# No separate stage of choosing experts: the top two are picked in blocks of four tiles inside the norm and expert stages

## The chip, the cores and the metric

The kernel runs on one core of one Trainium2 chip. The metric is the device time of one execution in microseconds (us). Besides plain executions there is one profiled execution, and all rows below come from it.

## What is computed

A small early-fusion network on 128 images with 128 text tokens each (146 tokens of 64 features per item). After image tokens come: linear attention, a mixture of experts (6 experts, top 2), time mixing, softmax attention, and a second mixture of experts (8 experts with hidden size 170, top 2). The change touches the two mixtures. Cut to that:

```python
# first mixture (E=6)
rh = relu(norm(x) @ router_w1 + b1)
p  = softmax(rh @ router_w2 + b2)
top_w, top_i = top_k(p, 2)
w  = softmax(top_w)                      # weights of the two experts
x  = x + sum_over_top2(w * (relu(relu(xn@w1+b1)@w2+b2)@w3 + b3))
# second mixture (E=8): rms norm, softmax(xn @ router_w.T), top 2,
# weights divided by their sum, each expert w2(silu(w1 xn) * (w3 xn))
```

Both mixtures are computed densely: every expert runs on every token, and a gate (zero for all but two experts) multiplies the result.

## The kernel before

Activations lie as 128 partitions (two items side by side, 64 features each) by 9344 columns (`resid`, or `y` in the last part). The norm and expert stages cut the columns into 19 tiles (`NT`) of 492 columns (the last 488). Each engine has its own hand-written instruction stream per stage, and semaphores (`s["..."]`) tie them; a stage ends with a barrier. So the order of the work is written out by hand: within `norm_pass` each engine calls a `body(t, ...)` per tile, in which several tiles are at different steps.

- `norm_pass("n2", ..., router=1)`: TensorE centres tile t+2 (line L462), makes the mean of squares of tile t (L457) and the two router matmuls (L473, L483); ScalarE squares (L515), takes logarithm and exponential (L519, L528) and half of the router's relu (L537); VectorE multiplies (`normed`, L597), does the other relu half (L606) and copies the logits out (L583). Three banks of PSUM hold centred tiles, so the centring of a tile waits for the `normed` of three tiles earlier.
- `choose_experts("c0", ...)`: a chain on VectorE over the logits of all 19 tiles at once (123 partitions x 912 elements): maximum, subtract, exponential on ScalarE, sum, divide, best, one-hot, second best, one-hot, weights, gates. Each instruction waits for the one before it.
- `experts0`: first GpSimd copies the gates of a tile into `m_gf` (L1176), TensorE turns them (L1089), ScalarE copies them to `m_gt` (L1148); this runs for all 19 tiles ahead of the rest. Then 57 chunks (tile t, pair of experts c = 0, 1, 2): `first` (L1096), `second` (L1106), `third` of the chunk before (L1126), `spread` of the gates (L1113, matmul with `pick0`). For c = 0, `third` starts with the gated bias (L1121), and it waits for `added`, the four VectorE additions of the tile before into `resid` (L1201). VectorE also does `odd_out` (L1184) and `gated` (L1192), ScalarE `first_out` (L1153) and `even_out` (L1159).
- `norm_pass("n5", ..., router=2)`: an rms norm with a router. Per tile TensorE does L457, three filler matmuls (`keep_busy`, L402) and L492; VectorE does L597, an addition L610 and the copy of the logits L573.
- `choose_experts("c1", ...)`: the same chain over 123 x 1216 elements; SyncE loads the weights of the second mixture meanwhile, and ScalarE scales them (L1000, L1001).
- `experts1`: 19 x 11 = 209 chunks; each has L1254, L1259 (both up projections), L1269 (spread of the gates, bf16), L1279 (down projection) on TensorE, L1316 (silu) on ScalarE, L1353 and L1357 on VectorE. The gates are cut into three bf16 parts on GpSimd (L1327 to L1335) one tile ahead.

Of the kernel before, what the change touches and what calls it, by code (L numbers as in the profile page):

```python
# [54 lines left out]
def constants():  # L55
# [39 lines left out]
    c0 = np.arange(E0 * 128)[None, :]  # L95
    parts["pick0"] = ((r // D == c0 % 128 // D) & (r % D < 2 * E0) & (r % D % E0 == c0 // 128)).astype(np.float32)
# [48 lines left out]
def build(nc, ap, out, stop=99):  # L145
# [42 lines left out]
    with stack:  # L188
# [22 lines left out]
        b_e3 = sbuf(stack, "b_e3", [128, D])  # L211
        pick0 = sbuf(stack, "pick0", [128, E0, 128], F32R)
# [17 lines left out]
        with ExitStack() as ctx:  # L230
# [12 lines left out]
            raw_rt = sbuf(ctx, "raw_rt", [128, E1])  # L243
            spare = sbuf(ctx, "spare", [128, SPANS["pick1"][0] - keep_w])
# [17 lines left out]
            def load_small():  # L262
# [4 lines left out]
                for h in range(2):  # L267
# [8 lines left out]
                    for n in range(2):  # L276
                        small.append((b_e3[D * h + E0 * n:D * h + E0 * n + E0, :], ap["eb3"]))
# [20 lines left out]
            with nc.Block() as block:  # L298
# [10 lines left out]
                def _(pool):  # L309
# [4 lines left out]
                    nc.gpsimd.memset(b_e3[:, :], 0.0)  # L314
# [50 lines left out]
                def _(dve):  # L365
# [12 lines left out]
                    step(nc.vector.tensor_tensor(decay[:, T:T + REM], raw_decay[:, T:T + REM], table("causal")[:, T2:T2 + REM], ALU.mult))  # L378
                    n = step(nc.vector.tensor_scalar(unmix[:, :], mix[:, :], -1.0, 1.0, ALU.mult, ALU.add))
                    dve.wait_ge(prep, n)  # L380

# [23 lines left out]
        def norm_pass(tag, src, layer_norm=True, twice=None, keep=None, router=0, logits=None):  # L405
# [10 lines left out]
                        relued=1, odd_relued=1, scored=1, logits_out=1)  # L416
# [3 lines left out]
            logits_clear = plain(f"{tag}_logits_clear")  # L420

            with ExitStack() as ctx:
# [9 lines left out]
                if router == 1:  # L432
                    rh = sbuf(ctx, f"{tag}_rh", [128, 2, W])

# [11 lines left out]

                with nc.Block() as block:

# [54 lines left out]
                    def _(act):  # L503
# [4 lines left out]
                        def body(t, slot, stages):  # L508
# [24 lines left out]
                            if 3 in stages and group_done(t - 2):  # L533
# [4 lines left out]
                                                     bias=b_r1[D:D + h, :]).then_inc(s["odd_relued"].sem, 1)  # L538
                        straight(NT, body, LAST, first=-1, unroll=UNROLL)

                    @block.gpsimd
                    def _(pool):
                        if router == 1:
                            nc.gpsimd.memset(rh[:, :, :], 0.0).then_inc(ones_set, 1)
                        if router:
                            nc.gpsimd.memset(logits[:, :, :], 0.0).then_inc(logits_clear, 1)
# [12 lines left out]
                    def _(dve):  # L559
# [4 lines left out]

                        def body(t, slot, stages):
                            u = slot % 2
                            if LAST in stages and router == 2:
# [5 lines left out]
                                nc.vector.tensor_copy(dst, got).then_inc(s["logits_out"].sem, 1)  # L573
                            if LAST in stages and group_done(t + 1 - LAST):
# [10 lines left out]
                                last.then_inc(s["logits_out"].sem, 1)  # L585
                            if -1 in stages and twice is not None:
# [24 lines left out]
                        straight(NT, body, LAST, first=-1, unroll=UNROLL)  # L611

# [334 lines left out]
        def choose_experts(tag, logits, E, gates, weights=None):  # L947

            N = NT * 8
            made = plain(f"{tag}_chosen")
            exp_done = plain(f"{tag}_exp_done")
            gap_made = plain(f"{tag}_gap_made")

            with ExitStack() as ctx:
                prob = logits
                one = sbuf(ctx, f"{tag}_one", [GROUP, N, E])
                two = sbuf(ctx, f"{tag}_two", [GROUP, N, E])
                if weights:  # L960
                    raw_pick = sbuf(ctx, f"{tag}_raw_pick", [128, CH1 * 128])
                top = sbuf(ctx, f"{tag}_top", [GROUP, 6, N])

                def spread(row):
                    return top[:, row, :].unsqueeze(2).broadcast_to([GROUP, N, E])

                rank = table("rank")[0:GROUP, 0:E].unsqueeze(1).broadcast_to([GROUP, N, E])
                BEST, SECOND, GAP, W1, W2, TMP = range(6)

                loaded, scaled = plain(f"{tag}_loaded"), plain(f"{tag}_scaled")  # L970
                w2_in = plain(f"{tag}_w2_in")

                with nc.Block() as block:

                    @block.sync
# [1018 lines left out]
```

## Time and profile before

| what | us |
|---|---|
| median of three executions | 2429.13 (2428.89 to 2431.74) |
| the profiled execution, its own time | 2432.72 |
| its span on the core | 2430.9 |
| n2, from the first matmul to the last logits | 59.42 |
| choosing c0 | 27.31 |
| gates of all tiles, start of experts0 | 15.76 |
| experts0, the 57 chunks | 236.80 |
| n5 | 46.94 |
| choosing c1 | 31.45 |
| start of experts1 | 5.38 |
| experts1 | 650.35 |

The profiled execution takes 1.8 us more than its span, and 3.6 us more than the median. TensorE is busy for 2175.7 us, 89% of the span, VectorE for 72%, ScalarE for 51%, GpSimd for 10%. A row of the timeline gives start, duration, engine, line, operation, what is written and read, the shape, and in brackets how long the engine had been idle and what ended that. Consecutive matmuls overlap, so the distance between starts says what one costs, not its duration.

### The profile page before, as it was taken

How to read it: one execution, taken by the hardware profiler on the slowest of the kernel's cores; microseconds unless marked ns; L12 is line 12 of the kernel's file. 1: busy time of each engine (PE TensorE's matmuls, PEld its weight loads, DVE VectorE, ACT ScalarE, POOL GpSimd, SP SyncE). 2: the span in 40 equal slices, each digit the busy share in tenths (PEclk: the TensorE clock that was granted, in tenths of full speed). 3: DMA queues.
4: the chain of work that ended last, by engine and by line, in shares of the span. 5: the costliest groups of instructions: out<-in, count | busy, mean ns of one | idle time of the engine just before them, and what ended most of it. 6: DMA issues, size and time to landing. Idle time of an engine off the chain costs nothing. (4 is left out here: it accounts for less than half of the span.)

```text
span 2430.9 us, 52492 instructions
## 1 busy us (share of the span) xinstructions
PE 2175.7 (89%) x21541; PEld 1131.0 (47%) x21541; DVE 1742.2 (72%) x2144; ACT 1245.1 (51%) x2341; POOL 240.8 (10%) x341
## 2 busy tenths in 40 slices
PE   4899999999987699988878999998679999999999
PEld 2466666666653322236635666666523333333332
DVE  0377777777755466649986888884777777777777
ACT  1655555555545344464365888886623333333332
POOL 0011111111110000001131111110000000000000
PEclk8899999999998799999999999998889999999999
DMA  8000000000000000000000000000100000000000
GB/s 264 7 2 2 2 2 2 2 2 2 2 2 1 1 1 1 1 0 3 3 1 1 2 2 2 2 2 1 41 1 9 9 9 5 9 9 9 9 5 13
DMA packets 10253, 26.96 MB, mean 11 GB/s; under 512 B 4896, under 2 KB 7968, under 8 KB 8992
## 3 DMA queue, kind: packets, MB, share of 16 engines
q1 hardware_dynamic: 5328, 16.46, 1.9%
q10 hardware_dynamic: 4688, 7.15, 1.2%
q8 instruction: 173, 2.83, 0.5%
q14 instruction: 64, 0.52, 0.1%
HBM read 18.81 MB, written 4.78 MB: 10 GB/s over the span
## 5 line engine op out<-in xcount | busy, mean ns | idle before, releaser
L1316 ACT ACTIVATE e_silu<-banks 128x984 f32<-128x984 f32 (+3 forms) x209 | 207.0, 991 | 426.2 <-PE banks L1254 422.6
L1353 DVE TENSOR_TENSOR e_prod<-banks,e_silu 128x984 f32<-128x984 f32 (+3 forms) x209 | 247.0, 1182 | 139.9 <-ACT e_silu L1316 129.5
L882 DVE TENSOR_TENSOR a_sc<-banks,const 128x1168 f32<-128x1168 f32 x128 | 175.5, 1371 | 149.5 <-PE banks L710 149.3
L1357 DVE TENSOR_TENSOR e_hg<-banks,e_prod 128x984 f32<-128x984 f32 (+3 forms) x209 | 247.0, 1182 | 7.2
L1254 PE MATMUL banks<-normed,e_w 64*128 64x492 f32 (+2 forms) x836 | 228.8, 624 | 0.0
L1279 PE MATMUL banks<-e_hg,e_w 128*64 128x492 f32 (+2 forms) x836 | 218.3, 601 | 0.9 <-DVE e_hg L1357 0.9
L1259 PE MATMUL banks<-normed,e_w 64*128 64x492 f32 (+2 forms) x836 | 208.2, 575 | 0.4 <-DVE e_prod L1353 0.3
L1746 ACT ACTIVATE s_pr<-s_pr,s_mx 128x128 f32<-128x128 f32 x512 | 156.6, 393 | 19.4 <-DVE s_mx L1807 19.4
L723 PE MATMUL banks<-a_sc,a_xt 128*64 128x292 f32 x1024 | 154.1, 421 | 0.8 <-ACT a_gs L823 0.8
L867 POOL TENSOR_TENSOR a_qn<-a_q,a_di 128x584 f32<-128x584 f32 x64 | 91.6, 1430 | 493.4 <-ACT a_di L817 493.4
L806 ACT ACTIVATE a_relu<-banks 128x584 f32<-128x584 f32 x128 | 84.1, 657 | 105.9 <-PE banks L679 102.9
L823 ACT COPY a_gs<-banks 128x584 f32<-128x584 f32 x128 | 83.8, 655 | 95.5 <-PE banks L728 95.5
L1254 PEld LDWEIGHTS banks<-normed,e_w 64*128 64x128 f32 (+1 forms) x836 | 61.8, 182 | 150.1 <-issue 149.4
L1153 ACT ACTIVATE m_h<-banks,b_e 128x984 f32<-128x984 f32 (+1 forms) x57 | 61.6, 1081 | 130.2 <-PE banks L1096 130.2
L1259 PEld LDWEIGHTS banks<-normed,e_w 64*128 64x128 f32 (+1 forms) x836 | 79.5, 184 | 94.6 <-issue 50.9
L457 PE MATMUL banks<-n_sq,const 128*128 128x492 f32 (+1 forms) x190 | 103.8, 630 | 16.6 <-POOL n_sq L554 11.9
L597 DVE TENSOR_TENSOR normed<-banks,n_rstd 128x492 f32<-128x492 f32 (+1 forms) x57 | 38.2, 671 | 97.0 <-ACT n_rstd L528 97.0
L706 PE MATMUL banks<-a_qn,a_k 32*128 32x146 f32 x2048 | 99.7, 308 | 5.6 <-POOL a_qn L867 5.0
L462 PE MATMUL banks<-resid,const 128*128 128x492 f32 (+1 forms) x152 | 82.9, 635 | 24.2 <-PEq L179 20.9
L694 PE MATMUL banks<-a_qk,const 128*128 128x292 f32 x256 | 78.1, 428 | 27.3 <-ACT a_xt L810 26.8
L902 DVE TENSOR_TENSOR_SCAN a_ksum<-a_restart,a_k 128x584 f32<-128x584 f32 x64 | 100.2, 1566 | 0.1
L1192 DVE TENSOR_TENSOR m_hg<-banks,m_h 128x984 f32<-128x984 f32 (+1 forms) x57 | 67.4, 1182 | 43.1 <-PE banks L1113 42.5
(242 smaller groups left out, 4137.7 us busy)
## 6 DMA issues: line engine op xcount, KB each, us to landing
image<-in_x SPq DMA_DIRECT2D x4, 2048.0 KB, 16.7
out_h<-resid SPq DMA_DIRECT2D x18, 246.0 KB, 2.0
resid<-in_txt ACTq DMA_DIRECT2D x1, 4096.0 KB, 19.1
e_w<-in_w SPq DMA_DIRECT2D x4, 340.0 KB, 5.5
w_tok<-in_wtok SPq DMA_DIRECT2D x2, 400.0 KB, 4.9
spare<-in_const ACTq DMA_DIRECT2D x1, 713.0 KB
c_raw_pick<-in_const SPq DMA_DIRECT2D x1, 704.0 KB, 7.8
const<-in_const ACTq DMA_DIRECT2D x1, 701.0 KB
```

The source lines that it names most:

```text
L457: nc.tensor.matmul(bank[SUM[u]][:, 0:wide(t)], table("mean"), sq[:, u, 0:wide(t)], start=True, stop=True).then_inc(s["summed"].sem, 1)
L706: nc.tensor.matmul(bank[SCB + r][:, b * T:b * T + T], k[head(r), u, c, b, p * T:p * T + 128], qn[head(r), u, c, b, p * T:p * T + T], start ...
L723: nc.tensor.matmul(bank[GB_ + b][half(hh), 0:W], xt[:, u, 0, p, half(b)], sc[:, ring, hh:4:2, b * T:b * T + T], start=True, stop=False, sk ...
L882: nc.vector.tensor_tensor(sc[:, ring, :, :], psum[:, SCB:SCB + 4, 0:W], table("causal")[:, 0:W].unsqueeze(1).broadcast_to([128, 4, W]), AL ...
L902: nc.vector.tensor_tensor_scan(ksum[:, c, :, :].rearrange("p b w -> p (b w)"), restart[:, :], k[:, S % 2, c, :, :].rearrange("p b w -> p ( ...
L1254: mm = nc.tensor.matmul(bank[AB + b][0:n, 0:w], w1[half(b), 128 * c:128 * c + n], xn[half(b), span(t)], start=True, stop=True)
L1259: mm = nc.tensor.matmul(bank[BB + b][0:n, 0:w], w3[half(b), 128 * c:128 * c + n], xn[half(b), span(t)], start=True, stop=True)
L1279: mm = nc.tensor.matmul(bank[OUTB[t % 2]][half(b), 0:w], w2[0:n, c, :], hg[0:n, q, b, 0:w], start=(c == 0), stop=(c == CH1 - 1))
L1316: nc.scalar.activation(silu[0:n, :, 0:w], psum[0:n, AB:AB + 2, 0:w], ACT.Silu).then_inc(s["silu"].sem, 1)
L1353: nc.vector.tensor_tensor(prod[0:n, :, 0:w], psum[0:n, BB:BB + 2, 0:w], silu[0:n, :, 0:w], ALU.mult).then_inc(s["product"].sem, 1)
L1357: nc.vector.tensor_tensor(hg[0:n, at % RING, :, 0:w], psum[0:n, SPB:SPB + 2, 0:w], prod[0:n, :, 0:w], ALU.mult).then_inc(s["gated"].sem, 1)
L1746: last = nc.scalar.activation(pr[:, p, h, b, :], pr[:, p, h, b, :], ACT.Exp, bias=mx[:, p, h, b:b + 1])
```

## The change

1. `choose_experts` is gone. A class `Choice` makes the gates in five blocks of four tiles (the last of three), in 19 steps each; `choice.step(dve, k, n)` is step n of block k, one VectorE instruction of 123 x 192 elements (123 x 256 in the second mixture), five of them of 32 elements. A table PICKS places them: in n2 three steps a tile in tiles t = 9 to 12, 15, 16 and 17 to 20, and one in 13 and 21; in experts0 two a chunk; in n5 two a tile in t = 7 to 16; in experts1 one a chunk, in 76 of the first 86.
2. `norm_pass` does the maximum, the subtraction, the exponential (ScalarE) and the sum per tile (n5) or per pair of tiles (n2). The loading and scaling of the weights moves into n5.
3. `experts0` makes the gates of tile t+1 inside tile t: GpSimd cuts them into three bf16 parts, TensorE turns them into bank `SPB` (`gate_rows`), ScalarE copies them (`gate_out`). The spread and the bias use bf16: two matmuls of 64 rows for the spread, six for the bias.
4. Of the additions at a tile's end VectorE keeps the two even halves; ScalarE copies the two odd ones out of PSUM (`odd_halves`), and GpSimd adds them to `resid` (`odd_add`).

```diff
+        class Choice:
+            TILES, OPS = 4, 19
+            def step(self, dve, k, n):
+                dve.wait_ge(self.chosen, self.OPS * k + n)
+                if n in (0, 6):
+                    ins = nc.vector.tensor_reduce(best if n == 0 else second, p, AX.X, ALU.max)
```

In `norm_pass`, ScalarE, at the end of `body(t)`:

```diff
+                            if routed_done(t + 1 - LAST) and t + 1 - LAST >= BATCH:
+                                exp((t + 1 - LAST) // BATCH - 1)
+                            if weights and t in (6, 8):
+                                act.wait_ge(loaded, 80)
+                                w = weights[(t - 6) // 2]
+                                nc.scalar.activation(w[:, :], w[:, :], ACT.Copy, scale=ln2[:, :]).then_inc(weights_scaled, 1)
```

In `norm_pass`, VectorE: the first lines stand at the start of `body(t)`, ahead of `normed(t)`:

```diff
+                                nc.vector.tensor_tensor(routed(m), routed(m), routed_max(m), ALU.subtract).then_inc(s["shifted"].sem, 1)
+                                if m > 0:
+                                    total(m - 1)
+                            if router:
+                                for k, n in PICKS[router].get(t, ()):
+                                    choice.step(dve, k, n)
...
+                        def total(m):
+                            dve.wait_ge(s["exped"].sem, s["exped"].at(m))
```

In `experts0`, TensorE:

```diff
+                            rows_out = t + 1 if c > 0 and t + 1 < NT else t
+                            pe.wait_ge(s["gate_out"].sem, s["gate_out"].at(rows_out))
...
-                                pe.wait_ge(s["added"].sem, s["added"].at(t - 1))
+                                pe.wait_ge(s["even_added"].sem, s["even_added"].at(t - 1, 1))
+                                pe.wait_ge(s["odd_copied"].sem, s["odd_copied"].at(t - 1, 1))
...
-                        for t in range(NT):
-                            gate_rows(t)
-                        pe.wait_ge(s["gate_out"].sem, s["gate_out"].at(NT - 1))
+                        gate_rows(0)
...
+                            if at < ALL - CH and at % CH == 1:
+                                gate_rows(at // CH + 1)
```

In `experts0`, ScalarE and then GpSimd:

```diff
+                        def odd_halves(t):
+                            act.wait_ge(s["summed"].sem, s["summed"].at(t, CH - 1))
+                            act.wait_ge(s["added"].sem, s["added"].at(t - 1))
+                            for b in range(2):
+                                nc.scalar.copy(odd[half(b), 0:wide(t)], bank[OUTB + b][half(1), 0:wide(t)]).then_inc(s["odd_copied"].sem, 1)
...
+                        def odd_add(t):
+                            pool.wait_ge(s["odd_copied"].sem, s["odd_copied"].at(t, 1))
+                            pool.wait_ge(s["even_added"].sem, s["even_added"].at(t, 1))
+                            nc.gpsimd.tensor_tensor(resid[:, span(t)], resid[:, span(t)], odd[:, 0:wide(t)],
+                                                    ALU.add).then_inc(s["added"].sem, 1)
```

In experts0, TensorE's stream from the bias of one tile on reads so before (L1121 bias, L1126 `third`, L1113 `spread`, L1096 `first`, L1106 `second`):

```order
L1121 MATMUL banks<-m_gt,b_e 64x492 x2
L1126 MATMUL banks<-m_hg,w_e 64x492 x4
L1113 MATMUL banks<-m_gt,pick 128x492 x2
L1096 MATMUL banks<-normed,w_e 128x492 x2
L1106 MATMUL banks<-m_h,w_e 64x492 x4
```

and so after, in the second chunk of a tile (L1189 `second`, L1172 the turn of the next tile's gates, L1208 bias, L1213 `third`, L1198 `spread`):

```order
L1189 MATMUL banks<-m_h,w_e 64x492 x4
L1172 MATMUL banks<-const,m_gf 128x123 x4
L1208 MATMUL banks<-m_gt,b_e 64x492 x6
L1213 MATMUL banks<-m_hg,w_e 64x492 x4
L1198 MATMUL banks<-m_gt,pick 128x492 x2
```

Four turns of gates now stand ahead of the bias in each tile, and the bias has six matmuls for two.

In n2, VectorE's stream at an odd tile reads so after the change (L665 logits, L670 maximum, L672 subtraction, L635 and L637 the sum of the pair before and its reciprocal, L1083 to L1087 three steps, L691 `normed`, L700 the relu); before, L583 twice, L597 and L606 were all of it:

```order
L665 TENSOR_TENSOR logits<-banks,b_r 123x4x2x6
L665 TENSOR_TENSOR logits<-banks,b_r 123x4x2x6
L670 TENSOR_REDUCE n_mx<-logits 123x16
L672 TENSOR_TENSOR logits<-logits,n_mx 123x96
L635 TENSOR_REDUCE c_total<-logits 123x16
L637 RECIPROCAL c_inverse<-c_total 123x16
L1083 TENSOR_REDUCE c_top<-logits 123x32
L1085 TENSOR_TENSOR c_two<-logits,c_top 123x192
L1087 TENSOR_TENSOR c_two<-c_two,const 123x192
L691 TENSOR_TENSOR normed<-banks,n_rstd 128x492
L700 TENSOR_SCALAR n_rh<-banks,b_r 64x492
```

Seven instructions have moved ahead of `normed` there, and one of them, L635, waits for ScalarE's exponential.

## Rows read from the trace of the kernel before

**Rows 1.** Busy time by stage, from-to in us; then length, engines, PEclk, DMA

```profile
716.61:776.03 59.42, 56.64 (x232) 24.40 (x232) 22.01 (x48) 41.46 (x68) 0.74 (x1) 0.95 0.00 1
776.03:803.34 27.31, 0.00 (x0) 0.00 (x0) 24.74 (x25) 2.58 (x3) 0.00 (x0) 0.52 0.00 0
803.34:819.10 15.76, 11.56 (x76) 9.98 (x76) 0.00 (x0) 10.04 (x19) 6.01 (x20) 0.75 0.01 2
819.10:1055.90 236.80, 224.16 (x1330) 65.28 (x1330) 158.00 (x190) 95.73 (x114) 0.00 (x0) 0.99 0.00 1
1696.78:1743.72 46.94, 44.45 (x247) 34.23 (x247) 26.44 (x57) 35.25 (x58) 1.11 (x1) 0.96 0.00 1
1743.72:1775.17 31.45, 0.00 (x0) 0.00 (x0) 29.01 (x24) 6.50 (x5) 0.00 (x0) 0.55 0.31 78
1775.17:1780.55 5.38, 1.02 (x5) 0.71 (x5) 0.00 (x0) 0.00 (x0) 2.01 (x7) 0.50 0.03 6
1780.55:2430.90 650.35, 645.68 (x2999) 210.79 (x2998) 505.08 (x437) 217.15 (x229) 26.68 (x108) 1.00 0.02 8
```

**Rows 2.** Timeline of choosing c0: sizes and durations

```profile
777.48 1.11 DVE L1015 TENSOR_TENSOR logits<-logits,c_top 123x912 f32<-123x912 f32 x1
...
795.65 0.32 DVE L1038 TENSOR_TENSOR c_top<-c_top 123x152 f32<-123x152 f32 x1
...
796.00 0.33 ACT L996 ACTIVATE c_top<-c_top 123x152 f32<-123x152 f32 x1 [16.41 <-DVE c_top L1038]
```

**Rows 3.** Timeline of n2 at an odd tile, three engines

```profile
740.61 0.67 DVE L597 TENSOR_TENSOR normed<-banks,n_rstd 128x492 f32<-128x492 f32 x1 [1.31 <-ACT n_rstd L528]
...
741.24 0.67 ACT L537 ACTIVATE n_rh<-banks,b_r 64x492 f32<-64x492 f32 x1 [0.67 <-PE banks L473]
...
742.03 0.99 PE L462 MATMUL banks<-resid,const 128*128 128x492 f32 x2
```

**Rows 4.** Timeline of n5 and of the scaling in c1

```profile
1708.49 0.67 DVE L597 TENSOR_TENSOR normed<-y,n_rstd 128x492 f32<-128x492 f32 x1 [0.83 <-ACT n_rstd L528]
...
1709.66 0.22 DVE L573 COPY late<-banks 123x64 f32<-123x64 f32 x1
...
1710.70 0.67 DVE L597 TENSOR_TENSOR normed<-y,n_rstd 128x492 f32<-128x492 f32 x1 [0.82 <-ACT n_rstd L528]
...
1754.27 2.75 ACT L1000 ACTIVATE e_w<-e_w,ln 128x1360 f32<-128x1360 f32 x2 [6.11 <-DMA c_raw_pick<-in_const]
```

**Rows 5.** Timeline of experts0 around the end of a tile, and the next such end

```profile
872.53 0.71 PE L1113 MATMUL banks<-m_gt,pick 128*128 128x492 f32 x2
872.67 2.73 DVE L1201 TENSOR_TENSOR resid<-banks,resid 64x492 f32<-64x492 f32 x4
873.18 1.09 PE L1096 MATMUL banks<-normed,w_e 64*128 64x492 f32 x4
874.20 1.05 PE L1106 MATMUL banks<-m_h,w_e 64*64 64x492 f32 x8
875.46 1.04 PE L1121 MATMUL banks<-m_gt,b_e 64*64 64x492 f32 x4 [0.20 <-DVE resid L1201]
876.67 1.05 PE L1126 MATMUL banks<-m_hg,w_e 64*64 64x492 f32 x8 [0.17 <-DVE m_hg L1192]
...
884.75 2.73 DVE L1201 TENSOR_TENSOR resid<-banks,resid 64x492 f32<-64x492 f32 x4
```

**Rows 6.** Timeline of experts1: a bf16 spread, a product, an addition

```profile
1906.77 0.37 PE L1269 MATMUL banks<-e_gt,e_pick 64*128 64x492 bf16 x2
...
1907.18 1.18 DVE L1353 TENSOR_TENSOR e_prod<-banks,e_silu 128x984 f32<-128x984 f32 x1 [0.63 <-ACT e_silu L1316]
...
1930.70 0.66 DVE L1344 TENSOR_TENSOR resid<-banks,resid 128x492 f32<-128x492 f32 x1
```

**Rows 7.** Timeline of n4: GpSimd and VectorE, both reading SBUF

```profile
1242.73 1.37 POOL L554 TENSOR_TENSOR n_sq<-n_cent 128x492 f32<-128x492 f32 x1 [1.76 <-DVE n_cent L589]
1243.16 1.47 DVE L601 TENSOR_TENSOR normed<-n_cent,n_rms 128x492 f32<-128x492 f32 x1
```

More of the change, by code:

```diff
@@ L403, in keep_busy, with norm_pass @@
                                  start=True, stop=True)
-        def norm_pass(tag, src, layer_norm=True, twice=None, keep=None, router=0, logits=None):
+        def norm_pass(tag, src, layer_norm=True, twice=None, keep=None, router=0, logits=None, choice=None, weights=None):
             W = WIDE
@@ L611, in _ @@
                         straight(NT, body, LAST, first=-1, unroll=UNROLL)
+                        if router:
+                            total((NT - 1) // BATCH)
         def linear_attention(xn):
@@ L1061, in experts0 @@
+        def experts0(xn, gates, choice):
             CH = E0 // 2
             LAG = 1
-            s = signals(gate_fixed=1, gate_rows=1, gate_out=1, h1=CH, h1_out=CH, h2=CH, h2_even=CH, h2_odd=CH,
-                        spread=CH, gated=CH, summed=CH, even_added=1, added=1)
+            s = signals(gate_part=4, gate_fixed=1, gate_rows=1, gate_out=1, h1=CH, h1_out=CH, h2=CH, h2_even=CH, h2_odd=CH,
+                        spread=CH, gated=CH, summed=CH, odd_copied=2, even_added=2, added=1)
@@ new lines, in twice @@
+                            def twice(values):
+                                return values.unsqueeze(2).broadcast_to([GROUP, 4, 2, 2, E0])
+                            nc.gpsimd.tensor_copy(part[:, 0, :, :, :], g).then_inc(s["gate_part"].sem, 1)
+                            pool.wait_ge(s["gate_part"].sem, s["gate_part"].at(t, 0))
+                            nc.gpsimd.tensor_copy(third_of(0), twice(part[:, 0, :, :, :]))
+                            nc.gpsimd.tensor_tensor(left[:, :, :, :], g, part[:, 0, :, :, :], ALU.subtract).then_inc(s["gate_part"].sem, 1)
@@ L1180, in _ @@
+                            pool.wait_ge(s["gate_part"].sem, s["gate_part"].at(t, 3))
+                            pool.sem_inc(s["gate_fixed"].sem, 1)
+                        for t in range(NT - 3, NT):
+                            odd_add(t)
                     @block.vector
@@ L1208, in _, with experts1 @@
                             if t > 0 and c == 0:
-                                add(t - 1)
+                                add(t - 1, 0)
                             gated(t, c, at % 2)
-                        add(NT - 1)
-        def experts1(xn, gates, weights):
+                            if t > 0 and c == 0:
+                                add(t - 1, 1)
+                            for k, n in PICKS.get(at, ()):
+                                choice.step(dve, k, n)
+                        for b in range(2):
+                            add(NT - 1, b)
+        def experts1(xn, gates, weights, choice):
             s = signals(gate_part=4, gate_fixed=1, gate_rows=1, gate_out=1, gate_up=CH1, value_up=CH1, silu=CH1, product=CH1, spread=CH1,
@@ L1360, in _ @@
                                 add(t - 1)
+                            if 0 <= (at - 1) % 22 < choice.OPS and 0 < at <= 22 * (choice.BLOCKS - 1):
+                                choice.step(dve, (at - 1) // 22 + 1, (at - 1) % 22)
                         add(NT - 1)
```

361 lines of the change are left out of this document (220 added, 141 removed).

## Prediction, made before the changed kernel was timed

> **What bounds the kernel now.** I read the busy time by stage first [rows 1]. Look at TensorE's column and at the granted clock. In experts1 TensorE is busy 645.7 of 650.35 us at full clock: that stage is TensorE's. In experts0 it is busy 224.2 of 236.80, in n2 56.6 of 59.42, in n5 44.5 of 46.94. In the two stages of choosing it does nothing: 27.31 and 31.45 us, with VectorE busy for 24.7 and 29.0. Between c0 and experts0 lie 15.76 us in which the gates of all tiles are turned (11.56 us of TensorE), and before experts1 5.38 us. So 43.1 us stand between n2 and experts0, and 36.8 between n5 and experts1, and during most of them one engine works. Then come the timelines of the places where the removed work goes: n2 [rows 3], n5 [rows 4], a tile's end in experts0 [rows 5], a chunk of experts1 [rows 6].
>
> **Part 1, removed.** The choosing of c0 and the turning ahead: −43.1. What remains in their place is a start like that of experts1, 5.38 us from the end of choosing to the first expert matmul with the same three-part cut of one tile's gates [rows 1]; experts0 clears a buffer twice as large, so I take 6.0. Choosing c1 goes whole, −31.45, and its 5.38 stay. In the rows both starts have a granted clock of about half (0.50 and 0.75); both remain starts, so I count no gain of clock.
>
> **Part 2, what a step costs.** 912 elements took 1.11 us, 152 took 0.32 [rows 2]: 1.04 ns an element over 0.16 us. A step of 192 elements is then 0.36 us, one of 256 is 0.43, one of 32 is 0.20, and with the gap of about 0.04 between chained instructions 0.40, 0.47 and 0.24.
>
> **Part 3, n2 grows.** The steps would hide if only VectorE's occupation counted: it is busy 22.0 of 59.4 us [rows 1]. But at each odd tile from t = 7 on, `total` stands ahead of `normed`, and it waits for an exponential that ScalarE has queued behind its router relu. Before, `normed` starts at 740.61, the relu at 741.24, and the centring that needs `normed` at 742.03, 0.75 us after `normed` ended [rows 3]. After: the relu ends at 741.9, the exponential of 96 elements (no row; between 0 and 0.67, and near the 0.33 of 152 elements [rows 2]) at 742.2, sum and reciprocal take 0.6 (742.85), three steps 1.2 (744.05), `normed` 0.67 (744.7). The centring comes at 744.8, 2.75 us later. Without steps it is 1.55, with one 1.95. TensorE's next pair of tiles hangs on that centring, and so do the next relu and exponential, so I count it as lost each time: t = 7 1.55, t = 9, 11, 15, 17 2.75 each, t = 13 1.95, in all 14.5. In the tail VectorE has about ten instructions of the four sums and ten steps more with less beside them: +4, an estimate. n2: +18.5. Bounds: 7 if the idle time takes the waits up, and 22.
>
> **Part 4, n5 grows.** The period is 2.21 us (1708.49 to 1710.70), of which VectorE uses 1.17 for `normed` and the addition and 0.22 for the copy [rows 4]. Copy becomes maximum, subtraction and sum (0.26 + 0.26 + 0.20), so 1.9 a tile, and 2.8 with two steps. The loop over ScalarE's exponentials, sum, steps, `normed`, router matmul and next mean is as long, so I take 2.95 for the ten tiles with steps: +7.4. The two scalings (2.75 together [rows 4]) and the cast of the picks, of the size of one of them, 1.4 more, stand in ScalarE's queue ahead of the next tile's square; some 0.7 us of slack a tile covers part: +2.5. Eight tiles without steps +0.1 each, and the tail +1.3. n5: +12. Bounds 7 and 17.
>
> **Part 5, experts0.** Per tile of 12.08 us (872.67 to 884.75) [rows 5]. The spread: two matmuls took 0.71 together, in bf16 with 64 rows 0.37 [rows 6], three times: −1.0. The bias: it would follow `second` 0.9 us after 874.20, at 875.1; it waits for the fourth addition until 875.46, and `third` waits until 876.67 for the product that VectorE could only start after the additions. Bias and waits take 1.6 of the 2.5 us between 874.20 and 876.67, of which the bias alone would be 0.9. After the change the product stands behind one addition (0.68) and ends near 873.2 + 0.4 + 1.18 = 874.8, the second even half 0.7 later at 875.5. By then TensorE has done `second` (875.1 on the old scale, less 0.3) and the turn of the next gates, 11.56/19 = 0.6 us, so the bias starts at 875.4 or so: the wait of 0.7 is gone and 0.6 of turning has taken its place. Six bf16 bias matmuls in pairs are three passes where four half-passes in pairs took 1.04: 0.9, no change. ScalarE copies the odd halves (no row of that shape; its relu of 64 x 492 takes 0.67 [rows 3]) by 874, in time, and `gate_out` falls under bias and `third`. Sum −1.0 − 0.7 + 0.6 = −1.1 a tile, of which I take −1.05: −20 over 19. Bounds: 0 if another wait takes the place, and −28.
>
> **Part 6, experts1.** A step of 0.47 falls in VectorE's idle 0.63 ahead of each product [rows 6]; TensorE hides it, and if it did not, 76 steps would cost up to 36 us. In one chunk of each tile the addition of 0.66 [rows 6] has used that gap already: seven such, 0.3 each: +2.
>
> **Other edits.** Two more small DMA issues at the start, smaller constants, four more semaphores a stage, bf16 filler matmuls: 0, bounds ±1.5, hidden under the load of the text and the barriers. A colder first tile of experts0: +0.5.
>
> **Sum.** −43.1 + 6.0 + 18.5 = −18.6; experts0 −20 + 0.5 = −19.5; −31.45 + 12 = −19.4; experts1 +2. Total −55.5. The profiled execution took 2432.7, so 2377.2; it lies 3.6 over the median of 2429.1, which becomes 2373.6. Predicted: 2373.5.
>
> **The rivals.** *A, the forecast*: the order of waits in the norm stages costs 30 us of the 74.6 set free, 2362 to 2385, chance 0.52. *B, the norm stages hide the steps*: only occupation counts, n2 +7, n5 +8: 15.5 less, 2358. For it: VectorE is idle more than half of n2. Against it: the wait on the relu in program order. 0.18. *C, experts0 keeps its 12.1 us*: the spread at c = 1 waits for `gate_out`, or `third` for ScalarE's odd copies (its chunk already has 1.08 and 0.67 us to do); +20, 2393. 0.13. *D, a lock between GpSimd and VectorE*: in n4 a VectorE product with both inputs in SBUF took 1.47 us where it started 0.43 after a GpSimd product of 1.37; a product of that form alone takes 0.67 [rows 4], so it stood still until GpSimd was done [rows 7]. `odd_add` is such a product and is released by the even half right ahead of the choosing steps. A step may stand for up to 1.37, and the next `odd_out` with it. If 0.8 of it comes through in the eleven or so tiles with steps there: +9, 2382. 0.10. The Trainium skill ("SBUF — State Buffer", "Who interferes with whom") says that a VectorE instruction with two SBUF inputs contends with a GpSimd instruction that reads SBUF, and that whoever issues first holds the ports for the whole instruction; the trace of n4 agrees. *E, the steps in experts1 come through*: +34, 2407. 0.04. *F, slower than before*: `gated` of each chunk of experts0 loses its cover, since VectorE's queue holds a step ahead of `odd_out` and `third` waits for the product; 0.37 + 0.2 + 1.18 = 1.75 us in each of 57 chunks is +100, 2473. It decides from a tile of about 15 us on, against 12.08 now, with VectorE at 158 of 236.8 us busy [rows 1] against it. 0.03.
>
> **How the numbers follow.** A, C, D and B to its lower end lie in 2350 to 2394; left out are the far side of B and of C, E and F, about 0.2. Within 0.2% (4.9 us) is about what cannot be told from no change. All cases but F and a mishap of unknown kind end faster: 0.96, same 0.01, slower 0.03.
>
> **What would show it.** The gap without TensorE between n2 and experts0 near 6 us, between n5 and experts1 near 5.4. n2 about 78 us long, with `normed` at odd tiles released by ScalarE's exponential, and n5 about 59. Tiles of experts0 11.0 us apart. Experts1 within 3 us of 650. It would be wrong if n2 stays near 66 (B), if experts0 stays at 237 (C), or if VectorE's steps there last over 1 us (D).

## The result, and the profile after

The changed kernel took 2356.44 us (median of 4 runs, 2354.92 to 2356.93), the kernel before 2430.43 us beside it (4 runs, 2428.89 to 2433.44). The ratio is 0.9693, 95% interval 0.9676 to 0.9710: 74.0 us less, where the prediction had 55.5 less (2373.5) and a range of 2350 to 2394. Sign and range held; the sum behind them is off by 18.5, and that has several causes of both signs. The time came out nearest to rival B's 2358.

The stages of the changed kernel come first, as in [rows 1]: from-to in us, length, busy time of TensorE, its weight loads, VectorE, ScalarE, GpSimd, granted clock. They are n2, its handover to experts0, experts0, the softmax attention, n5, its handover, experts1.

```profile
716.99:798.48 81.49, 63.29 (x232) 27.30 (x232) 39.87 (x120) 44.08 (x79) 0.74 (x1) 0.85 0.00 1
798.48:804.43 5.95, 1.02 (x5) 0.70 (x5) 0.00 (x1) 1.28 (x1) 3.26 (x11) 0.50 0.00 1
804.43:1006.29 201.86, 196.67 (x1441) 64.97 (x1440) 153.71 (x215) 125.94 (x175) 49.55 (x123) 0.98 0.00 1
1242.25:1644.44 402.19, 359.62 (x5363) 243.58 (x5363) 329.81 (x480) 321.66 (x897) 47.17 (x37) 0.99 0.01 2
1644.44:1698.93 54.49, 47.63 (x247) 29.56 (x247) 39.45 (x114) 41.78 (x80) 1.11 (x1) 0.94 0.19 46
1698.93:1703.71 4.78, 1.01 (x4) 0.70 (x4) 0.00 (x1) 0.00 (x0) 2.01 (x7) 0.50 0.00 0
1703.71:2354.20 650.49, 646.38 (x2999) 211.21 (x2998) 524.26 (x513) 217.16 (x229) 27.16 (x108) 1.00 0.02 8
```

The softmax attention of the kernel before, which the prediction did not look at:

```profile
1289.85:1696.78 406.93, 366.02 (x5363) 257.02 (x5363) 329.82 (x480) 321.88 (x897) 47.24 (x37) 0.98 0.01 2
```

Set against [rows 1] these account for the difference of the two profiled executions, 2430.9 − 2354.2 = 76.7 us of span:

| stage | predicted | profile |
|---|---|---|
| n2 | +18.5 | +22.1 |
| c0 and turning gone, one start in their place | −37.1 | −37.1 |
| experts0 | −19.5 | −34.9 |
| softmax attention | 0 | −4.7 |
| n5 | +12 | +7.5 |
| c1 gone, start stays | −31.5 | −32.1 |
| experts1 | +2 | +0.1 |
| the rest (start, handovers, time mixing, n3, n4) | 0 | +2.4 |

n2. Three engines around one odd tile, the place of [rows 3] (start, duration; in brackets the idle time and what ended it):

```profile
737.65 0.26 DVE L672 TENSOR_TENSOR logits<-logits,n_mx 123x96 f32<-123x96 f32 x1
...
746.03 0.67 ACT L583 ACTIVATE n_rh<-banks,b_r 64x492 f32<-64x492 f32 x1 [0.50 <-PE banks L519]
746.72 0.28 ACT L598 ACTIVATE logits<-logits 123x96 f32<-123x96 f32 x1
747.04 0.25 DVE L635 TENSOR_REDUCE c_total<-logits 123x16 f32<-123x96 f32 x1 [2.83 <-ACT logits L598]
747.32 0.25 DVE L637 RECIPROCAL c_inverse<-c_total 123x16 f32<-123x16 f32 x1
747.61 0.35 DVE L1083 TENSOR_REDUCE c_top<-logits 123x32 f32<-123x192 f32 x1
748.67 0.66 DVE L691 TENSOR_TENSOR normed<-banks,n_rstd 128x492 f32<-128x492 f32 x1
749.38 1.61 PE L508 MATMUL banks<-resid,const 128*128 128x492 f32 x2 [2.40 <-DVE normed L691]
```

VectorE stands still for 2.83 us ahead of the sum. The logits that the exponential reads were ready at 737.91 (first row), and ScalarE did nothing for 0.50 us ahead of its relu; yet it gives the exponential only behind that relu, at 746.72. Then come sum, reciprocal and three steps, then `normed`, and TensorE has waited 2.40 us. Its centring took 1.61 us for the pair instead of 0.99: from 749.8 to about 756.7 the granted clock is 0.50, and again from 777.1 to 780.5 and from 784 to the end of n2. In the kernel before it was 0.50 in the first 6 us of n2 alone. That cost was in no term.

experts0. TensorE through one turn around a tile's end, for [rows 5]; and, from another tile, GpSimd and VectorE:

```profile
852.43 0.38 PE L1198 MATMUL banks<-m_gt,pick 64*128 64x492 bf16 x2
852.65 0.99 PE L1179 MATMUL banks<-normed,w_e 64*128 64x492 f32 x4
853.57 1.05 PE L1189 MATMUL banks<-m_h,w_e 64*64 64x492 f32 x8
854.56 0.64 PE L1172 MATMUL banks<-const,m_gf 123*128 123x123 f32 x4
855.13 0.60 PE L1208 MATMUL banks<-m_gt,b_e 64*64 64x492 bf16 x4
...
855.77 0.99 PE L1213 MATMUL banks<-m_hg,w_e 64*64 64x492 f32 x6
856.69 0.38 PE L1198 MATMUL banks<-m_gt,pick 64*128 64x492 bf16 x2
```

```profile
824.40 1.33 POOL L1280 TENSOR_TENSOR resid<-resid,m_odd 128x492 f32<-128x492 f32 x1 [17.15 <-DVE resid L1329]
824.68 1.27 DVE L1123 TENSOR_TENSOR gates<-c_one,c_two 123x192 f32<-123x192 f32 x1
```

Starts, not durations, are to be read here: from the spread to `first` 0.22 us (before 0.65), from `first` to `second` 0.92 (before 1.02). Even halves of consecutive tiles start at 842.41 and 852.57, 10.16 apart, where the prediction had 11.0. The second fence shows the lock of rival D: a step that otherwise takes 0.36 us took 1.27, ending 0.22 after GpSimd's `odd_add`. Seven steps of the stage lasted 1.1 to 1.3 us in this way. They cost nothing that the profile shows: tiles with such a step are 10.16 to 10.18 us apart (the first 10.42), and TensorE waits for VectorE's product only twice, both times in the last 6 us of the stage, where there are no steps (us in total, times, longest):

```profile
PE banks L1213 <- DVE m_hg L1324: 1.9, 2, 1.4
```

### The profile page after: what moved, and what is told of

Same layout as the page of the kernel before. It is cut to its first block and busy times, and to the rows that moved or that the text cites. A ratio compares the mean times of both kernels' runs of the same rounds, so it can differ in the third digit from the quotient of the medians.

```text
span 2354.2 us, 53162 instructions
## 1 busy us (share of the span) xinstructions
PE 2140.2 (91%) x21579; PEld 1098.4 (47%) x21579; DVE 1734.5 (74%) x2329; ACT 1266.2 (54%) x2409; POOL 289.2 (12%) x455
## 3 DMA queue, kind: packets, MB, share of 16 engines
HBM read 18.62 MB, written 4.78 MB: 10 GB/s over the span
## 5 line engine op out<-in xcount | busy, mean ns | idle before, releaser
L775 PE MATMUL banks<-normed,w_kq 64*128 64x292 f32 x512 | 98.2, 460 | 0.3 <-ACT a_xt L906 0.2
L1241 ACT ACTIVATE m_h<-banks,b_e 128x984 f32<-128x984 f32 (+1 forms) x57 | 61.7, 1082 | 65.3 <-PE banks L1179 64.9
L691 DVE TENSOR_TENSOR normed<-banks,n_rstd 128x492 f32<-128x492 f32 (+1 forms) x57 | 38.1, 668 | 78.2 <-ACT n_rstd L574 77.8
```

## Experiments

All are edits of the changed kernel (2356.4) unless said otherwise; ratios are to the kernel before, run on the same chip. Lengths of n2 are from ScalarE's loading of its table to the last sum: 60.4 before the change, 82.5 after.

### 1. Sum and steps behind `normed` in n2

```diff
-                                if m > 0:
+                                if m > 0 and not LATE:
                                     total(m - 1)
-                            if router:
+                            if router and not LATE:
                                 for k, n in PICKS[router].get(t, ()):
...
+                            if router and LATE:
+                                r = t + 1 - LAST
+                                if LAST in stages and routed_done(r) and r // BATCH > 0:
+                                    total(r // BATCH - 1)
+                                for k, n in PICKS[router].get(t, ()):
...
+                                    choice.step(dve, k, n)
```

> Edit: in the router's norm stage n2 alone, VectorE issues the sum over the exponentials, its reciprocal and the choosing steps of a turn at the turn's end, behind normed and the router relu, where the changed kernel issues them ahead of both. The same instructions run. Changed kernel: n2 81.5 us (716.99 to 798.48), total 2356. Theory W (normed at odd tiles waits for ScalarE's exponential behind the router relu, and then for the steps): normed is released by rstd again, n2 falls to 66 to 70 us, total 2342 to 2345. Rival O (VectorE's own work is what lengthens n2): n2 stays at 78 or more, total 2353 to 2357. Rival C (the granted clock of 0.50 from 750 to 757 and in the tail is what costs): n2 falls only by the 4 us of that dip, to 77, and only if the clock holds.

Measured 2338.63 us, ratio 0.9615 (0.9595 to 0.9636); n2 67.1.

```profile
743.75 0.67 DVE L693 TENSOR_TENSOR normed<-banks,n_rstd 128x492 f32<-128x492 f32 x1 [0.56 <-ACT n_rstd L574]
745.57 0.25 DVE L637 TENSOR_REDUCE c_total<-logits 123x16 f32<-123x96 f32 x1 [0.28 <-ACT logits L598]
747.38 0.67 DVE L693 TENSOR_TENSOR normed<-banks,n_rstd 128x492 f32<-128x492 f32 x1
```

`normed` is released by `n_rstd` again, the sum waits 0.28 instead of 2.83. The same instructions run, so VectorE's own work (rival O) is not what lengthened n2: their order gave back 15.4 of the 22.1 us. Nor is it the granted clock by itself (rival C), which would have left 77.

### 2. The exponential ahead of the relu in n2

```diff
+                            if router == 1 and group_done(t + 1 - LAST) and t + 1 - LAST >= BATCH:
+                                exp((t + 1 - LAST) // BATCH - 1)
                             if 0 in stages and twice is None:
                                 act.wait_ge(s["summed"].sem, s["summed"].at(t - 1))
...
-                            if routed_done(t + 1 - LAST) and t + 1 - LAST >= BATCH:
+                            if router == 2 and routed_done(t + 1 - LAST) and t + 1 - LAST >= BATCH:
                                 exp((t + 1 - LAST) // BATCH - 1)
```

> Edit: in n2 alone, ScalarE issues the exponential of the logits at the head of a turn, ahead of square, logarithm and the router relu, where the changed kernel has it behind them. VectorE's order stays: sum, reciprocal and steps ahead of normed. Changed kernel: VectorE idle 2.4 to 4.9 us ahead of the sum at each odd tile, n2 81.5. Theory W in its narrow form (the exponential's place behind the relu is the wait): the idle time ahead of the sum shrinks to under 1 us, the steps' 1.2 to 1.8 us ahead of normed stay, n2 69 to 73, total 2344 to 2348. Rival S (the steps ahead of normed do it, whatever the exponential does): the sum no longer waits, yet n2 stays above 77, total 2352 or more.

Measured 2335.80 us, ratio 0.9609 (0.9591 to 0.9627), the fastest with run 7; n2 65.4.

```profile
740.01 0.27 ACT L600 ACTIVATE logits<-logits 123x96 f32<-123x96 f32 x1
741.53 0.25 DVE L637 TENSOR_REDUCE c_total<-logits 123x16 f32<-123x96 f32 x1
742.98 0.67 ACT L585 ACTIVATE n_rh<-banks,b_r 64x492 f32<-64x492 f32 x1 [0.67 <-PE banks L519]
743.16 0.66 DVE L693 TENSOR_TENSOR normed<-banks,n_rstd 128x492 f32<-128x492 f32 x1
```

VectorE's order is untouched, and its idle time ahead of the sum is gone. (The 1.7 us between this n2 and run 1's are of the size of what the clock did at its start, 0.50 for about 7 us in run 1 and for 2.5 us here.) Moving one exponential of 0.28 us gave 17.1 us of n2, more than I expected (69 to 73 was the forecast): the wait was the whole of it, and sum and steps ahead of `normed` mostly fit into time in which it would have waited for `n_rstd` anyway. Of the 20.6 us in total 3 lie ahead of n2, where nothing was changed; executions vary by that much.

### 12. Both

> Edit: in n2 both, the exponential at the head of ScalarE's turn (2336 alone) and VectorE's sum and steps at the end of a turn (2339 alone). If both waits were separate and both on the path, n2 falls below 64 us (65.3 and 67.1 alone, 60.4 before the change, from table load to last sum), total 2331 to 2335. Rival: with the exponential early there is nothing left to take, and steps behind normed delay the next logits: n2 65 to 67, total 2335 to 2339.

The edit is that of 1 and 2 together. Measured 2338.44 us, ratio 0.9623 (0.9609 to 0.9638); n2 64.9, 0.5 us less than in run 2. The rival holds: one wait, and either edit takes it away.

### 3. Fillers of four bytes

```diff
+        filler = sbuf(stack, "filler", [128, 3 * 128], F32R)
...
-                nc.tensor.matmul(bank[n][:, 0:3 * 128], pick0[:, 0, :], pick0[:, 0:3, :].rearrange("p e m -> p (e m)"),
+                nc.tensor.matmul(bank[n][:, 0:3 * 128], filler[:, 0:128], filler[:, :],
```

> Edit: the changed kernel with the matmuls that only keep TensorE busy (259 of them) reading a four-byte table again, as before the change. Nothing else differs, but for one copy of 384 columns on VectorE at the start. Theory F (the bf16 fillers are shorter and gave 4.7 us in the softmax attention, which went from 406.9 to 402.2 us, and perhaps more elsewhere): softmax attention 406 to 407.5, total 2360 to 2363. Rival: the attention's gain came from elsewhere (clock, another start): it stays within 1 us of 402.2 and the total within 2 us of 2356.

Measured 2364.84 us, ratio 0.9716 (0.9693 to 0.9739), but one of the four executions took 2356.11, what the changed kernel takes. That one has no trace; its mean granted clock was 0.979, against 0.973 to 0.974 in the other three. In the profiled execution the softmax attention is back at 408.2 us. Ten us near its end, in the changed kernel, in this one, and in the kernel before:

```profile
1620.00:1630.00 10.00, 7.72 (x90) 5.86 (x92) 5.23 (x7) 8.26 (x23) 0.00 (x0) 1.00 0.01 2
```

```profile
1625.00:1635.00 10.00, 9.15 (x81) 8.63 (x74) 3.17 (x5) 6.28 (x17) 0.00 (x0) 0.63 0.01 2
```

```profile
1668.00:1678.00 10.00, 8.50 (x72) 7.07 (x71) 4.25 (x5) 7.05 (x23) 0.00 (x0) 0.50 0.00 0
```

The granted clock (third number from the end) stays at 1.00 in the first and falls in the others.

### 8. The kernel before, with bf16 fillers

The edit is that of run 3 on the kernel before, with a bf16 tile.

> Edit: the kernel before the change, with its 259 filler matmuls reading a bf16 table; nothing else differs. Theory F (four-byte fillers are followed by a fall of the granted clock to 0.50 near the end of the softmax attention, bf16 ones not): softmax attention 402 to 403 instead of 406.9, its last 28 us at full clock, total 5 us under before. Rival (the fall is chance): attention 406 to 408 and the total within 3 us of before.

Measured 2428.50 us over 10 runs against 2430.40, ratio 0.9986 (0.9975 to 0.9996). The attention takes 403.3 us instead of 406.9, yet the clock falls here too:

```profile
1662.60:1672.60 10.00, 8.45 (x102) 5.87 (x103) 4.72 (x6) 7.13 (x23) 0.00 (x0) 0.54 0.01 2
```

So the part of my theory that ties the type to the fall of the clock is wrong: the fall comes with either, also in the bf16 fillers of run 5, where the attention takes 404.2 us. Among executions with the fall the type is worth 3 to 5 us of the attention (four bytes 406.9 and 408.2, bf16 403.3 and 404.2); bf16 without the fall takes 402.2 (402.1 in run 4). Four bytes without it was not traced. By the medians of all executions the type gave this kernel only 1.9 us, and the fast execution of run 3 took no longer than the changed kernel, so the size of its effect is not settled. What makes the fall come stays open.

### 4. experts0 in four bytes

```diff
-        b_e3 = sbuf(stack, "b_e3", [128, 3, D], BF16)
-        pick0 = sbuf(stack, "pick0", [128, E0 // 2, 128], BF16)
+        b_e3 = sbuf(stack, "b_e3", [128, 3, D], F32R)
+        pick0 = sbuf(stack, "pick0", [128, E0 // 2, 128], F32R)
...
-                gt = sbuf(ctx, "m_gt", [128, 2, WIDE], BF16)
+                gt = sbuf(ctx, "m_gt", [128, 2, WIDE], F32R)
```

> Edit: the changed kernel with spread table, turned gates and the three-part bias of experts0 in four bytes instead of bf16; 64 rows, six bias matmuls and everything else stay, and the fillers stay bf16. Changed kernel: from one spread to the next matmul 0.22 us, from first to second 0.92, a tile 10.2 us; before the change 0.65, 1.02 and 12.08. Theory D (the type gives it): spread 0.65 to the next matmul, first 1.02, bias 0.3 to 0.6 longer, a tile 11.9 or so, total 2385 to 2390. Theory H (the halved rows, two matmuls beside each other, give it): spread 0.33, first 1.0, bias as before, a tile 10.6 to 10.9, total 2363 to 2370. Rival: neither is on the path (waits for VectorE set the tile): 10.2 and 2356.

Measured 2363.68 us, ratio 0.9725 (0.9706 to 0.9745); a tile 10.71 us.

```profile
853.42 0.49 PE L1200 MATMUL banks<-m_gt,pick 64*128 64x492 f32 x2
853.75 0.99 PE L1181 MATMUL banks<-normed,w_e 64*128 64x492 f32 x4
854.67 1.05 PE L1191 MATMUL banks<-m_h,w_e 64*64 64x492 f32 x8
856.23 0.89 PE L1210 MATMUL banks<-m_gt,b_e 64*64 64x492 f32 x6
857.04 1.06 PE L1215 MATMUL banks<-m_hg,w_e 64*64 64x492 f32 x8
```

Theory H: from spread to `first` 0.33 us, against 0.65 with 128 rows and 0.22 in bf16. Halving the rows gives 0.32 of the 0.43 us, the type 0.11. And `first` to `second` is 0.92 in four bytes as well, so the type did not take the 0.10 that it lost. The halved rows are what is left, but no run shows them by themselves.

### 5. The odd halves back on VectorE

```diff
-                                add(t - 1, 0)
-                            gated(t, c, at % 2)
-                            if t > 0 and c == 0:
-                                add(t - 1, 1)
+                                add(t - 1, 0)      # even and odd half of each
+                                add(t - 1, 1)
+                            gated(t, c, at % 2)
```

> Edit: in experts0 of the changed kernel the odd halves go back to VectorE: all four additions of a tile stand between odd_out and gated of the next tile's first chunk, GpSimd's odd_add and ScalarE's copies are gone. Changed kernel: tile 10.16 us, TensorE waits 1.9 us in the whole stage, steps there last up to 1.27 us. Theory B (moving the odd halves took the waits of bias and third off the path): VectorE's two more additions of 0.66 stand ahead of gated, TensorE waits for gated again, 1.0 to 1.8 us a tile, tile 11.2 to 12.0, total 2374 to 2391. Rival N (TensorE alone bounds the tile and has slack to give): tile 10.2 to 10.5, total 2356 to 2363. In both, if the lock between GpSimd and VectorE is what stretched the steps, no step of 192 elements lasts over 0.45 us.

Measured 2414.20 us, ratio 0.9927 (0.9904 to 0.9949): 58 us slower, far outside what either theory gave. Of 17 tiles 13 take 13.9 to 14.2 us and four 12.3 to 12.4. One tile end of the 13.9, and the wait of a tile of 12.3:

```profile
905.27 0.67 DVE L1326 TENSOR_TENSOR resid<-banks,resid 64x492 f32<-64x492 f32 x1
905.98 1.18 DVE L1317 TENSOR_TENSOR m_hg<-banks,m_h 128x984 f32<-128x984 f32 x1
907.08 0.35 DVE L1091 TENSOR_TENSOR c_two<-c_two,c_top 123x192 f32<-123x192 f32 x1
907.31 1.02 PE L1172 MATMUL banks<-const,m_gf 123*128 123x123 f32 x4 [2.08 <-DVE m_hg L1317]
908.26 1.03 PE L1207 MATMUL banks<-m_gt,b_e 64*64 64x492 bf16 x4
```

```profile
826.75 0.61 PE L1172 MATMUL banks<-const,m_gf 123*128 123x123 f32 x4 [2.08 <-DVE m_hg L1317]
```

The direction is theory B's, the size is not. Two things were missing from it. The turn of the next gates, which the change put ahead of the bias, waits for `gated` itself, so the bias that used to run under that wait [rows 5] now stands behind it. That alone gives the tile of 12.3, just above theory B's 12.0. And in 13 of the 17 tiles the granted clock falls to 0.50 for some 3 us after the same wait of 2.1 us: in the first fence the turn takes 1.02 us instead of 0.64 and the bias 1.03 instead of 0.60, where in the other four tiles nothing changes (turn 0.61). The stage has a granted clock of 0.90. Worked out from these tiles, the wait cost about 36 us (17 times 2.1) and the clock about 21 (13 times 1.6). Steps are back at 0.35 us, which is what the lock predicts once GpSimd adds nothing. Runs 9 and 10 take this apart.

### 9. Two additions ahead of `gated`, two behind

The edit is that of run 5, but `add(t - 1, 1)` stands behind `gated` again.

> Edit: the four additions of a tile on VectorE as in the run of odd halves on VectorE (2414 us), but two stand ahead of gated and two behind it; there all four stood ahead. GpSimd still adds nothing. Theory Q (what cost 58 us there was the place ahead of gated: turn and third of the first chunk both wait for it, and nothing covers them): gated starts 1.4 us earlier, TensorE's wait for it falls from 2.1 us a tile to under 1, but bias now waits for the last addition, a tile 11.2 to 12.6, total 2375 to 2400. Rival V (VectorE's load as such): two more additions a tile still stand in its queue, total stays at 2410 or more.

Measured 2383.39 us, ratio 0.9812 (0.9795 to 0.9828); a tile 11.64 us. VectorE's load is the same as in run 5, so the 31 us between them are place, not load. About 11 of them are the tile itself, 11.64 instead of 12.3; the rest is the clock, which stays at 1.00 from tile to tile here. The other 27 against the changed kernel are two waits of 0.7 a tile (us in total, times, longest, over 16 tiles):

```profile
PE banks L1207 <- DVE resid L1326: 11.2, 16, 0.7
PE banks L1172 <- DVE m_hg L1317: 11.1, 16, 0.8
```

### 10. The four additions as in 5, the turn behind bias and `third`

```diff
-                            if at < ALL - CH and at % CH == 1:
-                                gate_rows(at // CH + 1)
                             if at >= LAG:
                                 third(*divmod(at - LAG, CH), (at - LAG) % 2)
+                            if at < ALL - CH and at % CH == 1:
+                                gate_rows(at // CH + 1)
```

> Edit: all four additions on VectorE ahead of gated (2414 us as it was), and the turning of the next tile's gates behind bias and third of the first chunk instead of ahead of them. Theory T (the turn waits for gated, and in TensorE's order it holds back the bias matmuls that used to cover that wait): bias runs under the wait, which shrinks from 2.1 us to 1.3 or so, and gate_out is uncovered for 0.6 to 0.9: tile 12.4 to 13.2, total 2380 to 2402. Rival: the place of the turn does not matter, 2410 or more, or the uncovered gate_out costs as much as it gives.

Measured 2395.39 us, ratio 0.9858 (0.9843 to 0.9873); a tile 12.45. TensorE's waits over 15 tiles:

```profile
PE banks L1207 <- DVE resid L1326: 11.9, 15, 0.9
PE banks L1198 <- ACT m_gt L1235: 11.3, 15, 0.8
PE banks L1212 <- DVE m_hg L1317: 5.7, 14, 0.4
```

The 19 us that come back lie in the range of theory T, but the tile is 12.45 where run 5 had 12.3 at full clock: at full clock the uncovered `gate_out`, 0.75 us a tile, costs as much as the covered bias gives, as the rival said. What comes back is the clock. The one wait of 2.1 us has become three of at most 0.9, and the granted clock is 1.00 in every tile.

### 11. The turn late, with the exponential early

The edit is that of run 10's loop, on the kernel of run 2 (2335.8).

> Edit: the changed kernel with the early exponential in n2 (2336), and in experts0 the turn of the gates behind bias and third. Step of the prediction: gate_out falls under bias and third. If that cover matters, the spread of the next chunk now waits for ScalarE's copy of 0.57 and two handovers, 0.8 to 1.2 us in each of 18 tiles: 2350 to 2358. Rival (gate_out is hidden wherever the turn stands): 2334 to 2338.

Measured 2358.79 us, ratio 0.9709 (0.9695 to 0.9724): +23. A tile takes 11.49 us, and TensorE waits for both (17 tiles):

```profile
PE banks L1200 <- ACT m_gt L1238: 12.8, 17, 0.8
PE banks L1210 <- DVE resid L1331: 8.1, 17, 0.7
```

The prediction's step that `gate_out` falls under bias and `third` is shown: without that cover it costs 0.75 a tile. The second line I had not expected: the turn also fills the time in which the bias would wait for the even half.

### 6. Sum and steps behind `normed` in n5

The edit is that of run 1, for n5.

> Edit: in the router's norm stage n5 alone, sum and choosing steps stand at a turn's end, behind normed and the addition. Changed kernel: n5 54.5 us (1644.44 to 1698.93), tiles 2.70 us apart where two steps go in, 2.18 where none does; before the change 2.21 and 46.9. Theory W (steps ahead of normed lengthen the loop): tiles with steps 2.2 to 2.4 us apart, n5 50 to 52, total 2351 to 2354. Rival A (ScalarE with exponential, two scalings and the cast is what lengthens n5): n5 53.5 or more, total 2355 to 2358.

Measured 2357.46 us, ratio 0.9692 (0.9672 to 0.9711): no change, so theory W is wrong for n5. Two tiles of this run:

```profile
1677.21 0.67 DVE L693 TENSOR_TENSOR normed<-y,n_rstd 128x492 f32<-128x492 f32 x1
1678.38 0.21 DVE L635 TENSOR_REDUCE c_total<-late 123x8 f32<-123x64 f32 x1
1679.93 0.67 DVE L693 TENSOR_TENSOR normed<-y,n_rstd 128x492 f32<-128x492 f32 x1
```

They are 2.72 us apart, as in the changed kernel (1673.65 to 1676.35, 2.70), and no row of VectorE between them has idle time. Here it is VectorE's occupation that sets the tile, in whatever order; the rival named ScalarE, which is wrong as well for these tiles.

### 7. The early exponential, with run 6

> Edit: both, the exponential at the head of a turn in n2 and sum and steps at a turn's end in n5. If the two add up: n2 65.4, n5 50 to 52, total 2331 to 2334 against 2336 for the first alone. Rival: what n5 gains is lost to the start of the last stage, or n5 gains nothing: 2335 to 2337.

The edit is 2 and 6 together. Measured 2334.61 us, ratio 0.9602 (0.9581 to 0.9622), no difference from run 2 that could be told. It is the fastest that was run, 22 us under the changed kernel; what does it is the place of the exponential.

## Why the prediction was right, and where it was wrong

**What bounds the kernel, and Part 1.** The two gaps were read rightly: 5.95 us from n2 to experts0 (6.0 forecast) and 4.78 from n5 to experts1 (5.4). The −43.1 + 6.0 and −31.45 hold within 0.6 us. "About half" was loose for the clock of both starts, though: in [rows 1] it is 0.75 while the gates are turned, and the one start that took that place ran at 0.50.

**Part 2, the steps.** Forecast 0.36, 0.43 and 0.20 us for 192, 256 and 32 elements; they took 0.36, 0.42 and 0.19; the reciprocal of 32 elements took 0.35.

**Part 3, n2.** The mechanism was right: the sum waits for an exponential that stands behind the relu, at each odd tile from t = 7, and runs 1 and 2 show that this wait is the price. Rival B's time, 2358, came out nearly, but not its cause: n2 took 81.5, not 66. The size was low, +18.5 against +22.1. Missing was the clock: after a wait of 2.4 us TensorE ran at 1.2 GHz for 7 us, it did so again in the tail, and one odd tile had an idle time of 4.9 us ahead of the sum instead of 2.8. The Trainium skill ("PSUM — Partial Sum Buffer", "Engine vs sequencer instructions") says that ScalarE's and VectorE's queues are strictly first in, first out. The trace agrees: an exponential of 0.28 us, ready at 737.91, came behind the relu at 746.72, though ScalarE had nothing to do for 0.50 us ahead of the relu.

**Part 4, n5.** +12 forecast, +7.5 measured. The failed step is "the loop over ScalarE's exponentials ... is as long, so I take 2.95". The tiles with steps are 2.6 us apart on average (1668.24 to 1691.62, nine intervals), where the sum of VectorE's occupation had been 2.8 in the same paragraph: 2.70 to 2.83 where both steps have 256 elements, and 2.26 to 2.48 where small ones of 32 stand, which the sum had counted as full. Run 6 shows that occupation rules and the order does not matter. The start, where the clock is at half until 1654 (for 7 us, against 3 before the change), took some 2 us that were not in the sum.

**Part 5, experts0.** The largest miss: −1.05 a tile forecast, −1.92 measured, −34.9 instead of −19.5 over the stage. Three terms were low by about 0.3 each. The first is the spread's −1.0. I subtracted durations, 0.71 and 0.37, of instructions that overlap in the array; what the path feels is the distance to the next start, 0.65 and 0.22, three times: −1.3. The Trainium skill ("TensorE: Matmul & The Clock Gate", "Back-to-back issue gap") has an isolated gap of N/2.4 + 2.5 ns at full clock, 208 ns for 492 columns as an estimate, while its "Single matmul latency" holds a constant besides; the trace agrees, with 0.22 between starts and 0.38 of duration for the two spread matmuls of 64 rows, which ran beside each other: in four bytes two of 64 rows took half the time of two of 128 (run 4). Next, `first` to `second` shrank by 0.10 in each chunk, −0.3, which no term had. Last, from `second`'s start to the next spread, around turn, bias and `third`, the sum had −0.7 + 0.6; starts are 3.46 us apart before (874.20 to 877.66) and 3.12 after (853.57 to 856.69): −0.34, mostly because the six bias matmuls took 0.64 (855.13 to 855.77) and not 0.9. That makes −1.9. The row of the kernel before that [rows 5] does not have:

```profile
877.66 0.71 PE L1113 MATMUL banks<-m_gt,pick 128*128 128x492 f32 x2
```

What run 5 showed is how much the step "the product stands behind one addition" carries: without it the tile is 12.3 us at full clock, and 13.9 where the clock falls. Rival C, a tile that keeps 12.1, was near in size only; the wait it would have come from is another than the two that C named.

**Rival D.** The lock was there as drawn from [rows 7], 1.27 us for a step of 0.36. By the prediction's own sign, steps that last over 1 us, D would have come true; but the step about its price was wrong: none of it reached TensorE. The Trainium skill ("SBUF — State Buffer", "Who interferes with whom") says that whichever was issued first holds the ports until it is done. The trace agrees: the step ended 0.22 us behind GpSimd's addition.

**Part 6, experts1.** +2 forecast, +0.1 measured: all 76 steps vanish in idle time ahead of the product, in the seven chunks with an addition too. TensorE waited 0.7 us for VectorE in the stage.

**Other edits.** Taken as 0 ± 1.5, they were not: the softmax attention gave 4.7 us. I had put the bf16 fillers at 0 as hidden under the load of the text and the barriers, yet 115 of the 259 stand in this attention, 60 of them in its last 22 us. Runs 3 and 8 lay 3 to 5 us at the fillers' type in executions with a fall of the clock; by whole times its size is not settled.

**The sum.** Against 76.7 in the profiled executions: experts0 −15.4, attention −4.7, n5 −4.5, experts1 −1.9, handover −0.6, against n2 +3.6 and +2.4 of small stages. Together −21.

**Rival A, the forecast.** It had the order of waits in the norm stages cost 30 us, and they grew by 29.6; that this agrees is in part luck, as n2's miss and n5's have opposite signs. By runs 2 and 6 the order cost 17 of the 22 us in n2 and nothing in n5.

## What to carry to other kernels

When a step is put into another engine's turn, follow what it waits for to its place in that engine's queue: here an exponential of 0.28 us, put one relu too late, cost 17 us, and moving it cost nothing. Price a TensorE instruction by the distance to the next start, not by its duration. An engine that is idle for half of a stage (n2) or a quarter (experts0) can still set its time by the order of its queue, and one whose rows show no idle time sets it whatever the order (n5): the row ahead of the waiting instruction tells which.

## What the runs showed of the hardware

- TensorE's granted clock fell from 1.00 to 0.50 after some idle times of about 2 us and not after others. In n2 it fell for 7 us after 2.40 us and not after 2.23 us ten us later; in run 5 for some 3 us after 2.1 us in 13 of 17 tiles. A wait of 2.1 us so cost 2.1 us in some tiles and 3.7 in others (12.3 and 13.9 against 10.2). Waits of 0.7 to 0.9 us in runs 9 to 11 were not followed by a fall.
- The fall near the end of the softmax attention came with four-byte and with bf16 fillers and stayed away in other executions of the same stage. Executions of run 3 differed by 9 us (2356.1 and 2365.1) with mean granted clocks of 0.979 and 0.973; where in the fast one the clock stayed up was not traced.
- In four bytes two spread matmuls of 128 rows started 0.65 us ahead of the next, two of 64 rows in different halves of the array 0.33.
- A VectorE instruction of 32 elements with both inputs in SBUF took 1.10 us beside a GpSimd addition of 128x492 (0.19 without it), one of 192 elements 1.27 us (0.36 without it).
